# Row maxima of two of the four query blocks as plain reductions, with the causal mask added by TensorE

## The diff under test

Before, every row maximum was one `tensor_tensor_reduce` for one head and one query block: it added the mask `maskS` to the scores and accumulated the maximum. A unit had ten granules: four with query block 3 of a head, four with query blocks 2 and 0 of a head, two with query block 1 of two heads. After, a unit has eleven granules: four with block 3, four with block 2, two with block 1 of two heads, one with block 0 of all four heads. Blocks 3 and 2 keep the accumulating form. For blocks 1 and 0, TensorE adds the mask of the diagonal 128 columns in PSUM with one more matmul per head (identity times `maskD`), and VectorE takes the maxima of all heads of the granule in one `tensor_reduce`. The PSUM bank alternates by a count that runs on through the units, as eleven is odd.

```diff
-NSG, NTG = 10, 5
+NSG, NTG = 11, 5
...
         maskS = CB[:, 4 * P:8 * P]
+        maskD = CB[:, 7 * P:8 * P]
...
         def granule(n):
             if n < 4:
-                return ((n, 3, 0),)
+                return 3, (n,)
             if n < 8:
-                return (n - 4, 2, 0), (n - 4, 0, 3 * P)
-            return (2 * (n - 8), 1, 0), (2 * (n - 8) + 1, 1, 2 * P)
+                return 2, (n - 4,)
+            if n < 10:
+                return 1, (2 * (n - 8), 2 * (n - 8) + 1)
+            return 0, tuple(range(GH))
...
             # VectorE, reduces(b, k, n)
-                for h, i, at in granule(n):
-                    w = (i + 1) * P
-                    src = Sb[n % 2][:, at:at + w]
-                    last = dve.tensor_tensor_reduce(src, src, maskS[:, TT * P - w:], 1.0, LOW, ALU.add, ALU.max, MX[p][:, h, i:i + 1])
+                i, heads = granule(n)
+                w = (i + 1) * P
+                src = Sb[(k * NSG + n) % 2][:, 0:len(heads) * w]
+                if i >= 2:
+                    last = dve.tensor_tensor_reduce(src, src, maskS[:, TT * P - w:], 1.0, LOW, ALU.add, ALU.max, MX[p][:, heads[0], i:i + 1])
+                else:
+                    last = dve.tensor_reduce(MX[p][:, heads[0]:heads[0] + len(heads), i], src.rearrange("p (h s) -> p h s", s=w), AX.X, ALU.max)
                 last.then_inc(s["Sf"], 1)
...
             # TensorE, S(b, k, n)
-                dst = Sb[n % 2]
-
-                for h, i, at in granule(n):
-                    w = (i + 1) * P
-                    last = mm(dst[:, at:at + w], Q[p][0:SK, h, i * P:(i + 1) * P], K[p][0:SK, h, 0:w], start=True, stop=True)
+                dst = Sb[(k * NSG + n) % 2]
+
+                i, heads = granule(n)
+                w = (i + 1) * P
+                for m, h in enumerate(heads):
+                    last = mm(dst[:, m * w:(m + 1) * w], Q[p][0:SK, h, i * P:(i + 1) * P], K[p][0:SK, h, 0:w], start=True, stop=(i >= 2))
+                    if i < 2:
+                        last = mm(dst[:, m * w + i * P:(m + 1) * w], identb, maskD, start=False, stop=True)
                 last.then_inc(s["S"], 1)
```

## The computation

```python
q, k, v = jnp.split(x @ w_attn + b_attn, 3, axis=-1)      # 16 heads of 16
q, k = _apply_rope(q, cos, sin), _apply_rope(k, cos, sin)
scores = jnp.einsum('bhtd,bhsd->bhts', q, k)
scores = jnp.where(causal[None, None], scores, -jnp.inf)
attn = jax.nn.softmax(scores, axis=-1) * E ** (-0.5)
o = jnp.einsum('bhts,bhsd->bhtd', attn, v)
x = _layernorm(x + o @ w_proj + b_proj)
...
x = _layernorm(x + experts(x))                            # top 2 of 8
```

## Baseline

| | |
|---|---|
| median of three runs | 569.99 us (566.86 to 575.06) |
| the profiled execution: its time, its span | 570.63 us, 568.8 us |
| PE busy | 447.4 us (79%) |
| DVE busy | 294.9 us (52%) |
| ACT busy, POOL busy | 271.6 us, 190.1 us |
| row maxima on DVE (L726), with the reads of the accumulator | 120.6 + 35.8 us |
| scores for the maxima on PE (L916) | 67.2 us |
| first and last row maximum (L726) | 60.2 us, 268.3 us |

### One profiled run, no edit

One profiled execution on the slowest core, in us unless ns is written; L12 is line 12 of the kernel. 1 busy time (PEld: TensorE's weight loads), 2 busy tenths in 40 slices (PEclk: granted clock), 3 DMA queues, 4 the chain that ended last, 5 costly groups with the idle time before them and its releaser, 6 DMA issues.

```text
span 568.8 us, 10313 instructions
## 1 busy us (share of the span) xinstructions
PE 447.4 (79%) x2887; PEld 272.6 (48%) x2888; DVE 294.9 (52%) x963; ACT 271.6 (48%) x384; POOL 190.1 (33%) x295
## 2 busy tenths in 40 slices
PE   2998689998983898298874019999999999999900
PEld 1565135455541554054553005666666666666600
DVE  5366988878772777267478812222222232223323
ACT  0667057766783677277873423332333323333214
POOL 0000112132144214512181622554455444554322
PEclk9999579999996989889977559999999999999975
DMA  8367765644654454200201012432332233322254
GB/s 280 98 216 211 237 282 166 206 158 130 174 141 31 131 166 130 35 21 28 85 2 67 8 38 30 54 46 51 55 56 43 49 55 55 54 42 51 29 151 162
DMA packets 49763, 57.24 MB, mean 101 GB/s; under 512 B 12577, under 2 KB 43425, under 8 KB 48178
## 3 DMA queue, kind: packets, MB, share of 16 engines
q1 hardware_dynamic: 34162, 39.64, 23.7%
q0 software_dynamic: 8544, 10.44, 11.4%
q10 hardware_dynamic: 7024, 6.77, 3.8%
HBM read 38.84 MB, written 18.16 MB: 100 GB/s over the span
## 4 chain that ended last, share of the span: by engine, by line
PE 58%; DVE 15%; issue 7%; ACT 7%; DMA 5%; another core or an unknown queue 4%; SPq 1%; ACTq 0%; DVEq 0%; POOLq 0%
PE PS L1205 18%; PE PS L1226 12%; PE PS L916 6%; PE PS L955 6%; DVE PS L726 5%; PE PS L937 3%; PE PS L1219 3%; DMA qk_parts<-W 2%; PE PS L990 2%; DVE W L828 2%; ACT PT L605 2%; PE PS L384 2%; PE PS L1196 2%; ACT W L647 1%
## 5 line engine op out<-in xcount | busy, mean ns | idle before, releaser
L726 DVE CUSTOM_DVE_ANT_0 PS<-PS,CB 128x512 f32<-128x512 f32 (+3 forms) x256 | 120.6, 513 | 56.2 <-PE PS L916 32.7
L1205 PE MATMUL PS<-W,PT 128*128 x468 | 115.0, 382 | 3.4 <-issue 2.6
L605 ACT ACTIVATE PT<-PS 128x1024 f32<-128x1024 f32 x80 | 80.8, 1023 | 56.0 <-PE PS L938 39.2
L1130 POOL DMA_INDIRECT sum_rows<-PT,IDXA x39 | 61.7, 1582 | 95.7 <-ACT PT L1160 92.8
L916 PE MATMUL PS<-K,Q 96*128 96x512 bf16 (+3 forms) x256 | 67.2, 330 | 26.8 <-DVE MX L726 18.6
L1178 DVE SCALAR_TENSOR_TENSOR PT<-PS,CW,PT 128x512 f32<-128x512 f32 x39 | 29.3, 751 | 101.5 <-PE PS L1205 101.5
L1226 PE MATMUL PS<-W,PT 128*128 x312 | 73.8, 379 | 0.9 <-DVE PT L1182 0.9
L1226 PEld LDWEIGHTS PS<-W,PT 128*128 128x128 f32 x312 | 59.2, 190 | 12.6 <-issue 1.1
L1205 PEld LDWEIGHTS PS<-W,PT 128*128 128x128 f16 x468 | 44.2, 98 | 43.0 <-issue 7.6
L937 PE MATMUL PS<-Q,K 108*128 108x512 bf16 (+3 forms) x256 | 60.8, 308 | 0.1
L1149 ACT ACTIVATE PT<-PS 128x512 f16<-128x512 f16 x39 | 23.3, 597 | 72.5 <-PE PS L1196 61.6
(11 more groups left out here) (140 smaller groups left out, 598.8 us busy)
## 6 DMA issues: line engine op xcount, KB each, us to landing
W<-w1T SPq DMA_DIRECT2D x8, 1024.0 KB, 5.9
qk_parts<-W SPq DMA_DIRECT2D x16, 384.0 KB, 3.4
K<-qk_parts SPq DMA_DIRECT2D x96, 64.0 KB, 2.3
Q<-qk_parts SPq DMA_DIRECT2D x96, 64.0 KB, 2.4
W<-w2T SPq DMA_DIRECT2D x4, 1024.0 KB
W<-xT SPq DMA_DIRECT2D x4, 512.0 KB, 6.4
x_rows<-X1S ACTq DMA_DIRECT2D x4, 512.0 KB, 3.1
sum_rows<-X ACTq DMA_DIRECT2D x4, 512.0 KB, 5.0
```

The costliest lines, as they stand in the source:

```text
L605: act.activation(PT[n][:, :], STb[slot_of(k, n)].rearrange("p a n -> p (a n)"), ACT.Exp).then_inc(s["exp"], 1)
L726: last = dve.tensor_tensor_reduce(src, src, maskS[:, TT * P - w:], 1.0, LOW, ALU.add, ALU.max, MX[p][:, h, i:i + 1])
L1130: pool.indirect_dma_start(acc_dram, bass.IndirectOffsetOnAxis(ap=IDXA[:, j, 0:1], axis=0), YS[j % TRIO], None, compute_op=ALU.add).then_in ...
L1205: last = mm(dst, XGT[q][:, x_part, k, :], w1h[:, bass.ds(at, UNIT)], start=(k == x_part == w_part == 0), stop=(k == KC - 1 and x_part == 1))
```

## On the chip

The edit cost 1.2% of the run time.

| | before | after |
|---|---|---|
| median of ten runs | 571.89 us (566.86 to 575.09) | 578.67 us (573.72 to 584.60) |
| ratio after / before, 95% interval | | 1.0122 (1.0076 to 1.0168) |
| the profiled execution: its time, its span | 570.63 us, 568.8 us | 571.31 us, 569.4 us |
| PE busy, DVE busy | 447.4 us, 294.9 us | 461.2 us, 284.5 us |
| row maxima on DVE | 120.6 + 35.8 us | 79.1 + 18.0 + 32.9 us |

The kernel became slower by 1.2%, some 7 us. Ratios and their intervals are taken from the fast runs alone, so they need not equal the quotient of two medians.

The account below looks back on a forecast made before the run. No engine alone was taken as the limit: TensorE and VectorE wait for each other. VectorE's 8.6 us saving and TensorE's 7.7 us of added work nearly cancel, leaving about 2 us: 570 - 2 = 568 us, range 558 to 577 us.

Parts of the forecast that it names:

- The limit: neither engine alone, each waits for the other: From about 60 to 270 us, TensorE and VectorE pass two PSUM banks to and fro; neither alone is the limit.
- VectorE saves 0.54 us in a unit: Block 0 and 1 maxima: eight passes (1.00 + 1.64 us) give way to three reductions, 0.70 us each; 8.6 us in 16.
- TensorE gains 0.48 us of mask matmuls in a unit: Eight mask matmuls in a unit, 0.06 us each, add 7.7 us in 16; not worth full length because of idle time.
- In the others the two nearly cancel; I allow VectorE a little more: Units after the first two or three: VectorE's saving and TensorE's added work nearly cancel; about 2 us less in all.
- In the first units VectorE's saving comes off in full, 1 to 1.5 us: First two or three units: VectorE's 0.54 us a unit comes off in full, 1 to 1.5 us.
- The other side: TensorE sets the pace, 582.5 us: Full units: TensorE's 7.7 us come on top, eleventh handover adds 4.8 us; slower by over 2% had chance 0.12.

## Afterwards

### Why the prediction was wrong

The kernel became slower, by 1.2%, 571.89 to 578.67 us; a gain of about 2 us had been forecast, 568 us with 558 to 577. The main cause is the regrouping into eleven granules: alone, with the mask matmuls and the plain reductions both taken out, it took 577.39 us beside 571.61 us of the kernel before (ratio 1.0148, 1.0084 to 1.0212). What the plain reductions then save, the mask matmuls nearly spend again. A unit is one sequence and four heads, and there are 16. In the nine units in which nothing stands still and TensorE's clock doesn't change in any trace, the parts are, each from two kernels that differ in it alone: regrouping +2.47 us, plain reductions instead of accumulating passes -4.59 us, mask matmuls +4.26 us, together +2.14 us, which at the same rate is 3.8 us in 16 units. The parts hold for this order of steps: added to the kernel before, with its ten granules, the mask matmuls cost 2.81 us in these units.

Some of the rest goes with the clock. In the two profiles TensorE's granted clock fell to 0.50 for 3.4 us inside the ninth unit, which took 14.35 us in place of 12.89, and for 6.8 us behind the last maximum, where the way to the last routing matmul became 2.4 us longer; at both places it had stayed at 1.00 before. Whether the change brings these falls on stays open.

**The limit: neither engine alone, each waits for the other.** This held. In 88 to 118 us the chain of work ran through TensorE for more than three quarters and through VectorE for 22.0%, after the change 17.1%.

**VectorE saves 0.54 us in a unit.** About right, in part by luck: the plain reductions save 0.41 us in a steady unit and 0.51 us in the mean of the nine. A plain reduction of 512 columns measured 0.69 us against the bound of 0.70 us, but 0.61 us from start to start, so that by the same count VectorE's own work fell by 1.00 + 1.64 - 3 x 0.61 = 0.81 us, and only a part of it shortened the units. The Trainium skill, page "VectorE: DVE Perf Modes", section "The perf-mode tier table (the rule you actually need)", puts reductions and two-tensor operations from PSUM at the same base rate; the trace agrees, with 0.69 us for the reduction and 0.70 us for the accumulating pass of the same width.

**TensorE gains 0.48 us of mask matmuls in a unit.** Right in size, 0.06 us each. That it would not count in full, as both engines have idle time, was wrong in the changed kernel: taking the mask matmuls out shortened a steady unit from 10.05 to 9.57 us.

**"In the others the two nearly cancel; I allow VectorE a little more."** This is the step that failed. The two terms do nearly cancel, 0.51 against 0.47 us in a unit, and VectorE's is the larger, but the sum left out a third one that the prediction named and put at nothing: the eleventh granule, which has a price only in the sentence on the other side, 0.3 us. It measured 0.21 us in a steady unit and 0.27 us in the mean of the nine. Half of block 0 had been reduced in a shadow: two of its four passes lay beside TensorE's transposed scores, two on the chain. As a granule of its own at the end of the unit it comes right behind a long product, and both engines stand in front of it: with the regrouping alone VectorE waited 0.46 us for these scores and TensorE 0.42 us for their maxima, and all four passes lay on the chain.

**In the first units VectorE's saving comes off in full, 1 to 1.5 us.** Wrong: units 0 and 1 took 16.39 us where they had taken 15.73. TensorE's granted clock is at half there (0.53 in 58 to 70 us of the kernel before), so a mask matmul costs 0.11 us in place of 0.06, 0.9 us of work in a unit. The plain reductions did save 1.07 us in these two units together, but the regrouping cost 0.50 us and the mask matmuls 1.23 us; with the masks taken out they took 15.16 us.

**The other side: TensorE sets the pace, 582.5 us.** It had the direction, and two of the three terms, 7.7 us of masks and 4.8 us for the handover; at the rate of the nine units they are 7.6 and 4.4 us. It left out that VectorE's saving also counts, 8.2 us at that rate, because part of its passes had been on the chain, which went through VectorE for 22.0% before and for 17.1% after.

The standstills are no part of the cause, but they hide it: in two units of the loop TensorE, VectorE and ScalarE stood still for up to 10 us, for VectorE 20.9 us of waiting in the profile before and 7.4 us after, so that the two profiled spans differ by only 0.6 us. The kernel with every mask matmul issued twice took 572.60 us, less than the change, though its nine undisturbed units took 3.97 us more; its profile has almost no standstill. With GpSimd's 16 scatters in the loop, and the waits for them, left out of both kernels the standstills are gone, and the change costs 6.6 us, 549.34 to 555.92 us, 1.2% again.

### What to carry to other kernels

When two engines hand a few banks to and fro, cutting the work into one more piece is a term of the sum of its own, and it has to be read where the piece will lie: what it sits behind, and what had hidden it before. Work taken from one of the engines counts only where the chain passes through that engine. What work given to the other costs depends on the grouping: the same mask matmuls, 0.48 us of work, cost 0.48 us in a steady unit of eleven granules and 0.35 us in one of ten. Where whole times of variants don't follow the size of the edit, compare pieces of the trace that are free of the disturbance, a change of the clock included, and take the disturbance out of both kernels before a verdict.

### What the runs showed of the hardware

Leaving out 16 scatters of 128 rows, whose busy time on GpSimd is about 1 us each, and the waits for them took 24.5 us off the kernel before, 573.87 to 549.34 us on the same chip. Where they lie beside the loads of K and Q, TensorE, VectorE and ScalarE stood still together for up to 10 us, and SyncE's six issues of a load of Q took 10.56 us where the same six had taken 2.73 us a unit earlier:

```profile
156.80 2.73 SPq L471 DMA_DIRECT2D Q<-qk_parts  x6
...
169.52 10.56 SPq L471 DMA_DIRECT2D Q<-qk_parts  x6
```

Behind such a standstill TensorE's granted clock was 0.50, the lower of its two levels (1.2 and 2.4 GHz), and came back only within 182 to 190 us of the kernel before, where it was 0.82 on average. Without the scatters it was 1.00 from 130 to 250 us in place of 0.90, as the table by stretches of the kernel before without scatters says:

```profile
130.00:250.00 120.00, 107.86 (x962) 62.46 (x962) 94.10 (x411) 91.78 (x112) 30.19 (x110) 1.00 0.42 125
```

The clock fell without a standstill as well: in the kernel after it was 0.50 from 148.9 to 152.3 us, and in the 6.9 us before TensorE had been busy for 6.8 us at full clock.

What blocks the engines, and what sets whether a standstill lasts 0 or 10 us, stays open: its length varied between kernels with the same scatters, and no run here takes the two transfers apart.
